# A transformer block of cross attention and routed experts: new start, three buffers of query and key terms, another order of the turns, late weight blocks

## What was changed

- The terms have three buffers (`SLOTS3`) in place of two. A store writes both terms at once: 4 DMA issues for each chunk's terms in place of 8. The rows are ordered so that the load of `q_t` reads the four quads of a row in one piece. Q and K have semaphores of their own.
- The start is reordered: TensorE waits for `ident` alone and not for all of GpSimd's constants, runs four products of zeros first, and K goes ahead of Q. VectorE normalises chunks 0 to 2. Only blocks 0 to 2 are summed there; blocks 3 to 8 are summed in turns 2, 4, 6, 8, 10 and 12, in the bank AV between two `attend`, and quantised a turn later. The start's `k_t` clears are spread.
- Within a turn the halves of the scores are apart (`hh` 1, then 0) and interleaved with other products; the rest of each engine's order follows.
- `turn_negmax` issues one product of constants in place of three.
- `normalise2` moves from ScalarE to VectorE; token numbers and the running counts (`seen`) move from VectorE to GpSimd; VectorE's routing chain has fewer operations.

The diff, cut (orders of ScalarE and VectorE, the semaphores' names and the constants are left out):

```diff
+    SLOTS3 = 3
+    qk_dram = nc.dram_tensor("qk_terms", (SLOTS3, 2, 4, P, CH), F16).ap()
...
+        LATER = {k: e for k, e in zip((2, 4, 6, 8, 10, 12), range(3, BLOCKS))}
...
-            def store_terms(c, r, used):
-                if used:
-                    sp.wait_ge(terms_loaded[r], twos(c, r, -2) * 5)
-                for qk in range(2):
-                    sp.wait_ge(qk_lo_done, c * 2 + 1 + qk)
-                    carry_waits(sp)
-                    for t in range(4):
-                        part = t % 2 if qk == 0 else t // 2
-                        sp.dma_start(qk_dram[r, qk, :, t], qk_hl[:, r, qk, part, :]).then_inc(terms_stored[r], 16)
-            def load_terms(c, r, used):
-                sp.wait_ge(terms_stored[r], twos(c, r, 0) * 8)
+            def store_terms(c, qk):
+                s = c % SLOTS3
+                if c >= SLOTS3:
+                    sp.wait_ge(terms_loaded[s], uses(c - SLOTS3) * 5)
+                sp.wait_ge((q_lo_done, k_lo_done)[qk], c + 1)
                 carry_waits(sp)
-                if used:
-                    sp.wait_ge(st_done, (c - 1) * 4)
-                sp.dma_start(q_t[:, r], qk_dram[r, 0].rearrange("m t (d q) n -> (m t d) q n", q=QUADS)).then_inc(terms_loaded[r], 16)
+                for j in range(2):
+                    copies = qk_dram[s, qk, 2 * j:2 * j + 2] if qk == 0 else qk_dram[s, qk, j::2]
+                    sp.dma_start(copies.rearrange("t p n -> p t n"), qk_hl[:, c % 2, qk]).then_inc((q_stored, k_stored)[qk][s], 16)
+            def load_terms(c):
+                s = c % SLOTS3
+                sp.wait_ge(q_stored[s], uses(c) * 2)
+                sp.wait_ge(k_stored[s], uses(c) * 2)
+                carry_waits(sp)
+                if c >= SLOTS3:
+                    for hh in range(2):
+                        sp.wait_ge(st_done[hh], (c - SLOTS3 + 1) * 2)
+                sp.dma_start(q_t[:, s].rearrange("p q n -> p (q n)"),
+                             qk_dram[s, 0].rearrange("t (d m q) n -> (t d m) (q n)", m=4, q=QUADS)).then_inc(terms_loaded[s], 16)
                 for m in range(4):
-                    sp.dma_start(k_t[32 * m:32 * m + 32, r, :, :, m, :].rearrange("p q b s -> p (q b) s"),
-                                 qk_dram[r, 1, m].rearrange("t (d q) (b s) -> (t d) (q b) s", q=QUADS, s=S)).then_inc(terms_loaded[r], 16)
-            store_terms(0, 0, False)
-            sp.wait_ge(k_zeroed, 1)
-            load_terms(0, 0, False)
-            load_ffn_weights(1)
-            store_terms(1, 1, False)
-            load_terms(1, 1, False)
+                    sp.dma_start(k_t[m::4, s, :, :, m, :].rearrange("p q b s -> p (q b) s"),
+                                 qk_dram[s, 1].rearrange("t (d m q) (b s) -> m (t d) (q b) s", m=4, q=QUADS, s=S)[m]).then_inc(terms_loaded[s], 16)
+            store_terms(0, 1)
+            store_terms(1, 1)
+            store_terms(0, 0)
+            store_terms(1, 0)
             load_x(2)
             load_c(2)
-            store_terms(2, 0, True)
+            sp.wait_ge(k_zeroed, 1)
+            load_terms(0)
+            store_terms(2, 1)
+            store_terms(2, 0)
+            sp.wait_ge(k_zeroed, 2)
+            load_terms(1)
+            load_ffn_weights(1)
             sp.wait_ge(vconsts, 1)
...
+            def add_seen(c, k):
+                pool.wait_ge(onehot_done, c + 1)
+                if k >= 1:
+                    pool.wait_ge(seen_done, c)
+                nc.gpsimd.tensor_tensor(seen2[:, :], seen[:, :], onehot_b[:, 0, :], ALU.add).then_inc(seen_chain, 1)
+                pool.wait_ge(seen_chain, c + 1)
+                pool.wait_ge(pos_done, c + 1)
+                nc.gpsimd.tensor_tensor(seen[:, :], seen2[:, :], onehot_b[:, 1, :], ALU.add).then_inc(seen_done, 1)
...
             def turn_negmax(T, i, before_it):
                 before_it()
-                keep_awake(3)
-                pe.wait_ge(max_done, T * 2 + 2)
+                keep_awake(1)
+                for hh in range(2):
+                    pe.wait_ge(max_done[hh], T + 1)
...
+            def warm_up(times):
+                for _ in range(times):
+                    mm(M2[:, 0:256], zeros[:, 0:P], zeros[:, 0:256], start=True, stop=True)
+            pe.wait_ge(zeros_ready, 1)
+            warm_up(4)
             pe.wait_ge(wts_loaded, 16)
-            pe.wait_ge(consts, 1)
             proj_k(0, 0, nothing)
+            warm_up(1)
+            pe.wait_ge(ident_ready, 1)
             turn_x(0, 0, 0)
             proj_q(0, 0)
-            pe.wait_ge(qk_lo_done, 1)
+            proj_k(1, 1, lambda: pe.wait_ge(k_lo_done, 1))
+            mm(M2[:, 0:D], bv_col[:, 0:1].to_broadcast([P, P]), woT[:, :], start=True, stop=True).then_inc(bv_proj, 1)
+            pe.wait_ge(q_lo_done, 1)
             turn_x(1, 1, 1)
             proj_q(1, 1)
-            proj_k(1, 1, lambda: pe.wait_ge(qk_lo_done, 2))
-            mm(M2[:, 0:D], bv_col[:, 0:1].to_broadcast([P, P]), woT[:, :], start=True, stop=True).then_inc(bv_proj, 1)
-            for e in range(3):
-                sums(e, (ST[0], ST[1], AV)[e])
-            proj_v(0, lambda: pe.wait_ge(qk_lo_done, 4))
+            proj_k(2, 2, lambda: pe.wait_ge(k_lo_done, 2))
+            sums(0, ST[0])
+            pe.wait_ge(q_lo_done, 2)
             turn_x(2, 0, 2)
             proj_q(2, 0)
-            proj_k(2, 2, lambda: pe.wait_ge(v_done, 2))
-            for e in range(3, 6):
-                pe.wait_ge(thr_done, e - 2)
-                sums(e, (ST[0], ST[1], AV)[e - 3])
+            proj_v(0, lambda: pe.wait_ge(k_lo_done, 3))
+            sums(1, ST[1])
+            scores_a(0, 0, 0)
+            scores_a(0, 0, 1)
+            sums(2, AV)
+            pe.wait_ge(consts, 1)
             pe.wait_ge(bo_ready, 1)
-            scores_a(None, 0, 0, 80)
             turn_negmax(0, 0, nothing)
-            pe.wait_ge(thr_done, 6)
+            pe.wait_ge(thr_done, 2)
             def body(c, r, k):
-                if has(k):
-                    scores_st(c * 2, r, 0, k)
-                    scores_a(c * 2 + 1, r, 1, None)
-                if has(k - 1):
-                    attend(c * 2 - 1, 1 - r, 1, k - 1 + 1)
+                if has(k + 3):
+                    if k < 2:
+                        pe.wait_ge(q_lo_done, c + 3)
+                    turn_x(c + 3, 1 - r, k + 3)
                 if has(k + 1):
                     proj_v(c + 1, lambda: pe.wait_ge(attnT_ready, c - 1) if has(k - 2)
-                           else pe.wait_ge(qk_lo_done, (c + 3) * 2))
-                if has(k + 3):
-                    if k < 2:
-                        pe.wait_ge(qk_lo_done, (c + 3) * 2 - 1)
-                    turn_x(c + 3, 1 - r, k + 3)
-                if has(k):
-                    turn_negmax(c * 2 + 1, 1, lambda: pe.wait_ge(dest_done, c - 2) if has(k - 3)
-                                else pe.wait_ge(negmaxT_ready, c * 2 + 1))
+                           else pe.wait_ge(k_lo_done, c + 3) if k >= 1 else pe.wait_ge(v_done, 2))
+                if has(k - 1):
+                    if k - 1 in LATER:
+                        pe.wait_ge(thr_done, LATER[k - 1] + 1)
+                    attend(c * 2 - 1, 1 - r, 1)
                 if has(k + 3):
                     proj_q(c + 3, 1 - r)
+                if has(k):
+                    scores_st(c * 2, 0, 1)
+                    scores_a(c * 2 + 1, 1, 0)
                 if has(k - 2):
                     turn_n2(c - 2, r, lambda: pe.wait_ge(v_done, (c + 2) * 2) if has(k + 1)
                             else pe.wait_ge(attnT_ready, c - 1))
                 if has(k):
-                    scores_st(c * 2 + 1, r, 1, k + 1)
+                    scores_st(c * 2, 0, 0)
+                    scores_a(c * 2 + 1, 1, 1)
                 if has(k + 3):
                     proj_k(c + 3, k + 3, lambda: pe.wait_ge(hT_ready, c - 1) if has(k - 2)
                            else pe.wait_ge(v_done, (c + 2) * 2))
                 if has(k - 2):
-                    route(c - 2, lambda: pe.wait_ge(negmaxT_ready, c * 2 + 2) if has(k)
+                    route(c - 2, lambda: pe.wait_ge(negmaxT_ready, c * 2 + 1) if has(k)
                           else pe.wait_ge(dest_done, c - 2))
                 if has(k):
-                    attend(c * 2, r, 0, k)
-                if has(k + 1):
-                    scores_a(c * 2 + 2, 1 - r, 0, twos(c, r, 1) * 5)
+                    if k == 0:
+                        pe.wait_ge(thr_done, 3)
+                    attend(c * 2, r, 0)
+                    turn_negmax(c * 2 + 1, 1, lambda: pe.wait_ge(shifted_done, c - 1) if has(k - 2)
+                                else pe.wait_ge(negmaxT_ready, c * 2 + 1))
                 if has(k - 1):
-                    turn_attn(c - 1, 1 - r, lambda: pe.wait_ge(qk_lo_done, (c + 4) * 2) if has(k + 3)
+                    turn_attn(c - 1, 1 - r, lambda: pe.wait_ge(k_lo_done, c + 4) if has(k + 3)
                               else pe.wait_ge(hT_ready, c - 1) if has(k - 2)
```

(106 more changed lines are left out.)

311 lines of the change are left out of this document (150 added, 161 removed).

## The program it belongs to

```python
def xattn(query, ctx):                       # query = layernorm(x)
    Q, K, V = (heads(t @ W.T + b) for t, W, b in ((query, Wq, bq), (ctx, Wk, bk), (ctx, Wv, bv)))
    scores = jnp.einsum('bhqd,bhkd->bhqk', Q, K) / math.sqrt(8)
    out = jnp.einsum('bhqk,bhkd->bhqd', jax.nn.softmax(scores, axis=-1), V)
    return merge(out) @ Wo.T + bo

def bit_quant(W):
    scale = jnp.clip(jnp.mean(jnp.abs(W), axis=-1, keepdims=True), 1e-05, None)
    return jnp.clip(jnp.round(W / scale), -1.0, 1.0) * scale

def ffn(x):                                  # x = layernorm(...)
    h = layernorm(x) * ln_gamma + ln_beta
    shared = jax.nn.silu(h @ bit_quant(shared_w1).T) @ bit_quant(shared_w2).T
    probs = jax.nn.softmax(h @ router_w.T, axis=-1)
    e, p = argmax(probs), max(probs)         # one expert of 8 for each token
    return shared + p * (jax.nn.silu(h @ bit_quant(expert_w1[e]).T) @ bit_quant(expert_w2[e]).T)

x = x + xattn(layernorm(x), ctx)
x = x + ffn(layernorm(x))
```

## Baseline

| what | value |
|---|---|
| time, median of 3 | 363.68 us |
| the profiled execution: its own time, its span | 364.74 us, 362.8 us |
| TensorE busy, its weight loads busy | 270.8 us (75%), 226.0 us (62%) |
| VectorE, ScalarE, GpSimd busy | 193.8, 182.0, 124.5 us |
| mean granted TensorE clock | 0.904 of full speed |
| granted clock, 232 to 260 us | 0.61, then 0.50 |
| DMA share of the hardware queue | 32.3% |
| chain of waits, largest shares | SyncE's queue at L365 (store of terms) 16%, DMA of `k_t` 13%, SyncE's queue at L374 (load of `k_t`) 8% |
| SyncE: `qk_terms` stores, `q_t` loads, `k_t` loads | 128, 16 and 64 |
| one weight block's sums in the chain (L667, L669, L672) | 1.06 + 0.85 + 0.65 us |

### One profiled run, no edit

One profiled execution on the slowest core, in us unless ns is written; L12 is line 12 of the kernel. 1 busy time (PEld: TensorE's weight loads), 2 busy tenths in 40 slices (PEclk: granted clock), 3 DMA queues, 4 the chain that ended last, 5 costly groups with the idle time before them and its releaser, 6 DMA issues.

```text
span 362.8 us, 10604 instructions
## 1 busy us (share of the span) xinstructions
PE 270.8 (75%) x3493; PEld 226.0 (62%) x3494; DVE 193.8 (53%) x857; ACT 182.0 (50%) x449; POOL 124.5 (34%) x176
## 2 busy tenths in 40 slices
PE   1595887769979898897889888685039777877950
PEld 0383766556867677686778767574029776767940
DVE  4532465738646766767566666546914433445330
ACT  1426164355657656675667545820036665546620
POOL 7800010022334323442243413441202455255552
PEclk9999998698999999999999989955557999899995
DMA  7143775744345434553355430000033333233200
GB/s 231 40 114 115 180 255 138 215 119 103 96 110 136 113 86 126 126 141 84 99 127 135 123 86 31 32 30 29 29 103 84 93 85 104 73 92 107 62 29 0
DMA packets 64496, 37.05 MB, mean 102 GB/s; under 512 B 36782, under 2 KB 59570, under 8 KB 64192
## 3 DMA queue, kind: packets, MB, share of 16 engines
q1 hardware_dynamic: 61632, 30.07, 32.3%
q0 software_dynamic: 2816, 6.37, 5.0%
HBM read 20.60 MB, written 16.33 MB: 102 GB/s over the span
## 4 chain that ended last, share of the span: by engine, by line
SPq 30%; PE 21%; DMA 14%; issue 10%; DVE 9%; another core or an unknown queue 5%; ACT 5%; POOL 3%; ACTq 1%; POOLq 0%; DVEq 0%
SPq L365 16%; DMA k_t<-qk_terms 13%; SPq L374 8%; PE bank L801 3%; PE bank L667 3%; PE bank L669 2%; PE bank L782 2%; SPq L372 2%; PE bank L672 2%; PE bank L787 2%; SPq L419 1%; PE bank L547 1%; POOL out L524 1%; SPq L391 1%
## 5 line engine op out<-in xcount | busy, mean ns | idle before, releaser
L524 POOL DMA_INDIRECT out<-o_rows,o_idx x40 | 40.2, 1006 | 59.2 <-DVE o_idx L1348 48.5
L1052 DVE TENSOR_REDUCE negmax<-bank 128x8 bf16<-128x512 f32 x64 | 42.1, 683 | 15.9 <-PE bank L574 15.9
L487 POOL TENSOR_TENSOR rstd<-w2var,minus_half 128x2 f32<-128x2 f32 x16 | 11.2, 700 | 106.6 <-DVE w2var L1094 106.6
L881 ACT ACTIVATE e_t<-bank,lne 128x512 f32<-128x512 f32 x64 | 42.1, 684 | 9.9 <-PE bank L603 9.4
L801 PE MATMUL bank<-t,g 128*128 128x128 f32 (+1 forms) x320 | 43.1, 288 | 1.6 <-issue 0.8
L801 PEld LDWEIGHTS bank<-t,g 128*128 128x128 f32 x320 | 39.7, 200 | 2.5 <-issue 1.8
L499 POOL DMA_INDIRECT rows_by_expert<-rows,dest x32 | 32.1, 1003 | 22.9 <-issue 13.9
L615 PE MATMUL bank<-v_t,e_t 128*64 128x18 f32 x1024 | 35.6, 212 | 3.8 <-DVE attn L1064 3.4
L615 PEld LDWEIGHTS bank<-v_t,e_t 128*64 128x64 f32 x1024 | 32.9, 138 | 7.8 <-ACT e_t L881 4.2
L599 PE MATMUL bank<-negmaxT,sel 128*128 128x128 bf16 x256 | 34.1, 224 | 0.9 <-ACT negmaxT L875 0.8
L603 PE MATMUL bank<-q_t,k_t 128*128 128x64 f16 x512 | 34.1, 196 | 0.0
(11 more groups left out here) (166 smaller groups left out, 630.2 us busy)
## 6 DMA issues: line engine op xcount, KB each, us to landing
qk_terms<-qk_hl SPq DMA_DIRECT2D x128, 64.0 KB
in_rows<-rows_by_expert SPq DMA_DIRECT2D x40, 130.0 KB
q_t<-qk_terms SPq DMA_DIRECT2D x16, 256.0 KB
k_t<-qk_terms SPq DMA_DIRECT2D x64, 64.0 KB
w_in<-in_ffn SPq DMA_DIRECT2D x3, 768.0 KB, 5.4
rows_by_expert<-zeros SPq DMA_DIRECT2D x8, 130.0 KB, 2.2
x_all<-in_x SPq DMA_DIRECT2D x1, 1024.0 KB, 6.1
c_t<-in_ctx SPq DMA_DIRECT2D x1, 1024.0 KB, 8.7
```

The lines of the kernel that those rows point to most:

```text
L524: nc.gpsimd.indirect_dma_start(out, bass.IndirectOffsetOnAxis(ap=o_idx[:, r, i:i + 1], axis=0), o_rows[:, r, i, :], None, bounds_check=TOK ...
L881: fn(e_t[:, i, hh].rearrange("p a b c -> p (a b c)"), ST[hh][:, :], ACT.Exp, bias=lne_col, scale=SCALE).then_inc(e_done, 1)
L1052: v.tensor_reduce(negmax[:, i, 8 * hh:8 * hh + 8], A[hh][:, :].rearrange("p (a b) -> p a b", b=S), X, ALU.max, negate=True).then_inc(max_d ...
```

## Timing with the edit

Change in run time: -6.4%.

The changed kernel takes 340.78 us (median of 10, 336.38 to 349.93), the kernel before on the same chips 362.95 us (median of 10, 359.41 to 366.52). The ratio is 0.9356, with a 95% interval of 0.9301 to 0.9411, and 0.939 by the medians. Executions of one kernel spread by 2% before and 4% after; the ratios with an interval compare only the fast executions of each kernel, those within some 1.5% of its fastest, and the medians hold all of them.

A forecast was written before the change was run, and what follows sets the result against it. The prediction took TensorE to bound the turns and chains to bound their start and end. It summed 364 - 10 (start) - 12 (end) - 3 (turns) = 339 us, then 337 us for early turns' stalls, range 323 to 350 us.

The forecast's parts named there:

- The start gains 13 us and gives 3 back: Start: with fewer sums in the chain, first maxima come 13 us earlier; DMA queue use takes 3 back, 10 us gained.
- The sums of a block take 2.6 us: Turns: six blocks of sums moved there at 2.6 us each cost 15 us, with no loss at their neighbours.
- Early turns that stalled on SyncE's queue can give a few more: First turns: relief of stalls on SyncE's queue lowers the forecast from 339 to 337 us.
- The turns gain 3 us net: Turns: 1.2 us gained per turn over 15 turns, 18 us, against 15 us of sums; net 3 us.
- Four products of constants fewer free 1.4 us a turn: Turns: dropping four products of constants per turn, at 352 ns each, frees 1.4 us of TensorE.
- The end gains 12 us: End: blocks 6 to 8, 11.6 us up to the next routing step, go, with one or two shorter chains; 12 us.
- The named way to a slower kernel: Turns: half clock from fewer products and a shared bank add 40 us, about 380 us; chance of slower 0.03.
- costs little: Turns: moving `normalise2` to VectorE costs little, since VectorE is busy 9.18 of 14 us; no separate time given.

## Looking back

### Why the prediction of 337 us was right, and most of its terms were not

The main cause of the measured 6.4% (22 us by the medians), as far as the times show it, is the new way of the terms of Q and K. With two buffers in place of three the changed kernel took 351.73 us, with eight stores of one term per chunk in place of four stores of two 350.43 us, with both 351.99 us, against 340.78 us. So some 10 to 11 of the 22 us hang on them. In the traces the gain lies in the start, where the scores begin at 28.8 in place of 44.0 us, and in the first turns (up to turn 4), which take 48.4 in place of 63.3 us. With buffers and stores both undone the first turns took 58.8 us. Two other kernels in which the terms were left as changed took 51.8 and 53.0 us there, so 6 to 10 of the 14.9 us are due to buffers and stores together. The late weight blocks, which were to be the other half of the gain, cost time where they went: with all six back in the start and behind turn 16 the kernel took 0.906 of the time of before (interval 0.897 to 0.916), in place of 0.936. What is left of the gain, some 11 us and what these blocks cost, comes from the start, the order and the moves, which no run takes apart by time.

Each point begins with what the prediction had counted.

- The start gains 13 us and gives 3 back, because sums leave its chain. It gained 15.2. With three blocks' sums put back in the start the scores began at 34.4 us, and with the same start but blocks 6 to 8 behind turn 16 as well, at 38.9 us. So 5.1 to 9.6 of the 15.2 us come from the rest of the start. GpSimd's constants first, and TensorE behind all of them, moved the scores from 28.8 to 33.5 us when put back alone, where kernels with an unchanged start differed by 2 us; K ahead of Q, and normalising on VectorE, were not tried alone.
- The sums of a block take 2.6 us. That is their length at half clock, and both stretches of the kernel before from which it came ran so. In the changed kernel one block was summed at full clock (granted 1.00) and one at half clock (0.50):

```profile
77.83 0.68 PE L705 MATMUL bank<-w_abs,ones 128*128 128x256 f32 x2
78.35 0.61 PE L707 MATMUL bank<-w_abs,ones 128*128 128x128 f32 x4
78.79 0.50 PE L710 MATMUL bank<-ones,w_abs 128*128 128x1 f32 x4
79.16 0.69 PE L670 MATMUL bank<-wts,attnT 128*128 128x128 f32 x4
```

```profile
125.82 1.20 PE L705 MATMUL bank<-w_abs,ones 128*128 128x256 f32 x2
126.81 1.06 PE L707 MATMUL bank<-w_abs,ones 128*128 128x128 f32 x4
127.66 0.85 PE L710 MATMUL bank<-ones,w_abs 128*128 128x1 f32 x4
128.38 1.20 PE L670 MATMUL bank<-wts,attnT 128*128 128x128 f32 x4
```

From the first start to the start of what follows (L670) they took 1.33 and 2.56 us, and the six blocks 12.1 us, not 15. Three blocks in the start took 4.0 us in the kernel that began its scores at 34.4 us and 7.7 us in the one that began them at 38.9 us: most of the difference between these two is the clock.

- "Early turns that stalled on SyncE's queue can give a few more", 2 us in the sum. Of the gains this was mis-sized most: the first turns gained 14.9 us. The chain of waits before had it in plain view, with 16% of the span on the stores' queue and 13% on loads of `k_t`. Before, the queue waited 9.9 us in the first turns for a load of `k_t` to land before it could store again, and the next load stood behind that store; with three buffers no such wait was left.
- The turns gain 3 us net: 18 from products of constants, buffer and order, against 15 of sums. This is the term that failed: the later turns lost 16.4 us. The five blocks' sums in them would be 6.7 us at full clock. The granted clock fell from 0.99 to 0.89, and over 138.1 us a tenth of the clock is at most 14 us. So buffer, order and products together gained at most some 4 us there. A turn at full clock took 10.6 us in the changed kernel with all six blocks out of the turns, and 11.2 us in the kernel before with one product of constants; that 0.6 us is what buffers, order and moves were worth in such a turn, and products were not part of it.
- Four products of constants fewer free 1.4 us a turn. Busy time is not length. In the kernel before, one product in place of three made the first turns 13.0 us longer, with a clock of 0.72 in place of 0.89, and all the later ones 2 us shorter, and the kernel took 378 us in place of 361. In the changed kernel three in place of one left the median where it was, 340.9 us. The step that failed is that I priced them as work to be removed.
- The end gains 12 us, blocks 6 to 8 and shorter chains. It gained 10.9 us in the two traces. With blocks 6 to 8 put back alone the end took 6.8 us longer, and with all six back 4.4 us, so these blocks are 4 to 7 of the 10.9 us, not 11.6 of 12; no run shows what the rest is. With the three put back the time was no worse, 334.95 us.

The named way to a slower kernel was that fewer products leave TensorE at half clock in the turns. The clock did fall, and cost up to 14 us in the later turns. But fewer products are not shown to be the reason: with three back the clock in the later turns was 0.88, with one 0.89, and the kernel before with one kept 0.98 there. The sums are not the whole reason either: with none in the turns it was 0.91. So the reason stays open. A suspect that no run tested is the new order with the move of `normalise2` to VectorE, which I had said costs little: in the changed kernel TensorE waited 4.9 us in the turns for ScalarE's `hT`, the turned rows behind `normalise2`, with the sums out of the turns 6.4 us, and in the kernel before not at all. Rows of such a wait, in turn 8, one of those with a late block (its sums follow at 125.8 us):

```profile
119.00:120.00 1.00, 0.49 (x9) 0.17 (x5) 0.81 (x3) 0.00 (x0) 0.96 (x2) 1.00 0.38 133
120.00:121.00 1.00, 0.00 (x0) 0.00 (x0) 0.76 (x2) 0.47 (x2) 0.92 (x3) 1.00 0.44 145
121.00:122.00 1.00, 0.76 (x6) 0.74 (x6) 0.40 (x1) 0.72 (x3) 0.68 (x2) 1.00 0.83 251
122.00:123.00 1.00, 1.00 (x25) 0.98 (x26) 0.64 (x4) 0.64 (x2) 0.00 (x0) 0.80 0.00 0
123.00:124.00 1.00, 1.00 (x18) 0.79 (x16) 0.72 (x5) 0.00 (x0) 0.20 (x1) 0.50 0.00 0
```

The first number behind the stretch's length is TensorE's busy time, and the granted clock stands behind the five engines: TensorE stood idle for 1.7 us up to 121.2 us, and from 122.6 us its granted clock was half, 1.2 in place of 2.4 GHz, up to 132.8 us, with the block's sums inside. The Trainium skill, TensorE: Matmul & The Clock Gate, section What's actually happening, says that "the default state is throttled, and activity releases the throttle". The traces agree in that the clock fell behind an idle stretch here, and in that the kernel before with fewer products had the lower clock in its first turns.

The right total was therefore partly luck. The errors were -5 us at the start, -13 in the first turns, +19 in the later ones, +1 at the end and -2 in the FFN steps, and they cancel. I had said 27 us less; the two traces differ by 26.5 us and the medians by 22.2 us.

What stays open: what lowers the clock in the later turns, how much the order within a turn is worth, the moves of `normalise2` and of the counts, which of the start's other edits gave its 5 to 10 us, and whether the costs of two buffers and of eight stores add (the ratio with both undone, 0.983, has an interval from 0.968 to 0.998).

### What to carry to other kernels

Read the gain from the chain, not from busy shares: where a store, a wait for a landing and a load share one in-order queue, look at the number of buffers and of issues together. Here either one undone cost 10 us, and by the medians both undone cost no more. A length read in the trace holds for the clock of its stretch: the same sums took 1.33 us at full clock and 2.56 us at half. Work that leaves a start or an end for a full pipeline is not free there; put it back alone and time it, since here it cost 2 to 3%. Products that only fill may hold the clock up, and they can be judged only by taking them out of the kernel at hand: out of the old order they cost 4.6%, out of the new one nothing that could be measured.

### What the runs showed of the hardware that was not expected

A VectorE operation that began during a clear of `k_t` on GpSimd ended only with the clear. The timeline of the changed kernel's start, GpSimd's row and VectorE's rows:

```profile
13.80 3.51 POOL L483 MEMSET k_t<- 128x4096 f16 x1
```

```profile
L1234 DVE TENSOR_SCALAR xn<-x_all,mv,rstd x6: 339/768/3304, 6.2 to 14.4; 128x128 f32<-128x128 f32 x6
...
14.17 3.37 DVE L1234 TENSOR_SCALAR xn<-x_all,mv,rstd 128x128 f32<-128x128 f32 x2
```

The same operation took 339 ns at its shortest and 3304 ns here, ending at 17.5 us, just behind the end of the clear at 17.3 us. The turn of x for chunk 2 came behind it, at 17.7 us. An earlier clear, from 1.8 to 5.3 us, held `negmean`, a small VectorE operation, for 1.11 us in place of 0.17 us, while the statistics of `x` (L1063) took their usual 0.49 us beside it, so not every operation is held. The Trainium skill, GPSIMD Engine Reference, section Key points, says that GpSimd shares its SBUF interfaces with VectorE, with contention for VectorE's instructions in a 2-port mode or with two SBUF inputs. The trace agrees that some operations are held and others not, with a price of 3 us for one; the mode they ran in it doesn't show.

The granted clock also differed between executions of one kernel: with all late blocks out of the turns, from 351.9 us at a mean of 0.833 to 327.01 us at 0.904. The same code of the start reached full clock at about 27 us in one trace and past 38 us in another, and its scores began 4.5 us apart. On this kernel a comparison of one execution each would have been worth little.
